# A fused attention, scan and feed-forward kernel: register values of the FFN's loops kept for a loop body, and rotated queries and keys signalled bank by bank

## The chip, the cores and the metric

The kernel runs on one core of one Trainium2 chip. The metric is the device time of one launch in microseconds; lower is better. A core has a matmul engine (TensorE, PE in the profile), a vector engine (VectorE, DVE), a scalar engine (ScalarE, ACT), a general engine (GpSimd, POOL) and a queue that issues transfers (SyncE, SP). Each runs its own instruction stream; they meet through semaphores.

## The reference

Four blocks are added one after another to a stream `x` of 2 x 1024 tokens of 128 features, each on the layer norm of `x`: a linear attention, the FFN block, a bidirectional RWKV scan, and the FFN block again with the same weights. The change lies in the FFN block alone, which has two layers:

```python
def _layer(x, wqkv, qs, ksc, wo, lg, lb, w1, b1, w2, b2):
    h = shift_token(x)
    q, k, v = jnp.split(h @ wqkv, 3, axis=-1)          # 8 heads of 64
    q = l2norm(q) * qs
    k = l2norm(k) * ksc
    q, k = rotary_xpos(q, k)
    o = local_attention(q, k, v)                        # windows of 64, one back
    x = x + o @ wo
    h = layernorm(shift_token(x)) * lg + lb
    a, g = jnp.split(h @ w1 + b1, 2, axis=-1)
    return x + (a * gelu(g)) @ w2 + b2
```

## The kernel before

`ffn` is called twice (`call` 0 and 1). A tile is 128 tokens of each of the two sequences (`b` = 0 and 1), and both layers run over the same 8 places, so there are `NG` = 16 tiles. The work on tile g is spread over four stages in four successive slots: projection, norms and rotation (`on1`); scores and softmax (`on2`, tile g-1); values, output projection and layer norm (`on3`, tile g-2); hidden layer, GELU and the way down (`on4`, tile g-3). The last stage's result goes back into `y0`, where the second layer reads it.

Each engine runs `slots`, which calls its `stage` once per slot: slots 0 to 3 are written out with whole numbers, slots 4 to 15 are a loop of six passes with two slots each, whose slot number is a register value, and slots 16 to 18 are written out again. The order inside a slot is a hand-written list of `run(...)` lines at the end of each engine's `stage`. Nothing plans it.

Engines wait by `w(eng, name, value)` (L1045), which calls `at_least` (its wait is L96): a semaphore of the FFN must have reached `G0 * PER[name] + value`. In the loop that total is an expression of the slot number. So are many addresses: `known` (L1037) wraps a value in `snap`. The values it names are the layer's place in the QKV weights (`layer1`), the place in the rotation tables (`tab1`), the tile's place (`at3`, `at4`), and the columns of scales and biases (`col_g`, `col_b`, `col_b2`, `cols_b1`). `build` sets `nc.disable_value_cache = True` at its start (L86), and every use of such an expression computes it anew in the engine's registers.

The places that the text speaks of, in a slot:

- TensorE: `project` (L1138) computes queries and keys into PSUM banks 0 and 1 (`qk_bank`), then values into `v_bank`. For b=0 all three come first in the slot; for b=1 the first two come after `turn_p(1)` and the third later. Before the first two it waits for `qk_rotated`: VectorE must have read the same two banks of the pass before. The third waits for `affine` (`hn`, b=0) or `hid_done`. Then come `hidden` (L1257), `similar` (L1155 to L1167), `turn_p` (L1190), `attend` (L1210), `turn_qk` (L1178), `out_proj` (L1224), `take_mean_off` (L1235), `variance` (L1240) and `down` (L1267).
- VectorE: `rotate(b, k)` reads bank k twice (L1441, L1442) and multiplies by two table rows; only the second instruction of k=1 signals `qk_rotated`. `normalise_mid` (L1490, L1492) makes `hn`; `give_out` (L1509) writes the tile's result to `y0`; L1427 copies values, L1462 inverts the softmax sums.
- ScalarE: squares of q and k (L1310), three GELUs (L1376), the norms (L1315 to L1322), softmax (L1332), copies, `c_sq` (L1345), and `v_inv` (L1353).
- GpSimd: `sum_halves` (L1560) adds the two rotated halves after `qk_rotated`; `scale_qk` (L1566) and `scale_probs` (L1573) scale.
- SP: the copies of `v_nat` to `v_mix` (L1091) and the weight loads of the second layer.

Of the kernel before, what the change touches and what calls it, by code (L numbers as in the profile page):

```python
# [37 lines left out]
ALU = mybir.AluOpType  # L38
# [926 lines left out]
def ffn(nc, t_in, sb, ps, S, call, y0, y_done, ident, centre, mean, identB, eps_col, cols, at_least,  # L965
# [8 lines left out]
    with ExitStack() as stack:  # L974
# [8 lines left out]
        h = s("h", [P, 2, B, P])  # L983
# [61 lines left out]
        def w(eng, name, value):  # L1045

            total = G0 * PER[name] + value
            at_least(eng, S[name], total)

        PER = dict(edge_in=1, h_in=2, qk_done=4, qkv_done=2, qk_squared=4, v_out=2, v_mixed_0=16, v_mixed_1=16, ss_in=2, ss_clipped=2, ss_log=2,  # L1050
                   qk_inv=2, qk_rotated=2, qk_summed=2, qk_normed=2, qk_turned=4, q_out=2, k_out=2, sim_done=4,
                   max_done=4, exp_done=4, sum_inv=2, p_normed=2, p_turned=4, p_out_lo=2, p_out_hi=2, pv_done=2,
                   o_out_0=1, o_out_1=1, wo_done=1, mid_done=1, h2_in=2, centred=1, squared=1, var_done=1,
                   var_log=1, var_inv=1, normed=1, affine=1, h2_edge=1, hid_mm=3, gelu_done=3, hid_done=3, w2_done=1)
# [12 lines left out]
        with nc.Block() as block:  # L1067
            @block.sync
            def _(sp):
                def load_wo(l):  # L1070
                    sp.dma_start(wo[:, :, :], t_in["wo"][l].rearrange("(c p) n -> p c n", p=P))\
                        .then_inc(S["ld_wo"], 16)

                def load_w1(l):
                    sp.dma_start(w1[:, :], t_in["w1"][l]).then_inc(S["ld_w1"], 16)

                def load_w2(l):
                    full = HID // P
                    sp.dma_start(w2[:, 0:full, :], t_in["w2"][l, 0:full * P, :]
                                 .rearrange("(c p) n -> p c n", p=P)).then_inc(S["ld_w2"], 16)  # L1080
                    sp.dma_start(w2[0:HC[-1][1], full, :], t_in["w2"][l, full * P:HID, :]).then_inc(S["ld_w2"], 16)

                load_wo(0)
                load_w1(0)
                load_w2(0)

                def stage(g, par):
                    w(sp, "v_out", 2 * g + 2)
                    w(sp, "pv_done", 2 * g - 2)
                    for rows, src in ((slice(0, WIN), par), (slice(WIN, P), 1 - par)):  # L1090
                        sp.dma_start(v_mix[rows, par], v_nat[rows, src]).then_inc(S[f"v_mixed_{par}"], 16)  # L1091

                last = NT + 2
                for g in range(4):
                    stage(g, g % 2)
                with sp.Fori(2, last // 2) as pair:
                    stage(sp.snap(pair * 2), 0)
                    stage(sp.snap(pair * 2 + 1), 1)
                w(sp, "wo_done", NT)
                sp.wait_ge(S["ld_wo"], 16 * (2 * call + 1))  # L1100
                load_wo(1)
                w(sp, "hid_mm", 3 * NT)
                sp.wait_ge(S["ld_w1"], 16 * (2 * call + 1))
                load_w1(1)
                w(sp, "w2_done", NT)
                sp.wait_ge(S["ld_w2"], 32 * (2 * call + 1))
                load_w2(1)
                with sp.Fori(last // 2, NG // 2) as pair:
                    stage(sp.snap(pair * 2), 0)
                    stage(sp.snap(pair * 2 + 1), 1)  # L1110


            @block.tensor
            def _(pe):
                def stage(g, par, on1, on2, on3, on4):
# [9 lines left out]
                    def project(b, parts=(0, 1, 2)):  # L1125
                        if b == 0:
                            w(pe, "h_in", 2 * g + 2)
                        if 0 in parts:
                            w(pe, "qk_rotated", 2 * g + b)
                        for k in parts:  # L1130
                            bank = (*qk_bank, v_bank)[k]
                            if k == 2:
                                w(pe, "v_out", 2 * g + b)
                                if b == 0:
                                    w(pe, "affine", g - 2)
                                else:
                                    w(pe, "hid_done", 3 * g - 6)
                            last = pe.matmul(bank[:, :], h[:, par, b, :],  # L1138
                                             wqkv_flat[:, bass.ds(layer1 + k * INNER, INNER)],
                                             start=True, stop=True)  # L1140
                            last.then_inc(S["qkv_done" if k == 2 else "qk_done"], 1)
# [263 lines left out]
            def _(dve):  # L1405
                def stage(g, par, on1, on2, on3, on4):
# [22 lines left out]
                    def rotate(b, k):  # L1429
                        if k == 0:  # L1430
                            w(dve, "qk_turned", 4 * g + 2 * b - 2)
                        w(dve, "qk_squared", 4 * g + 2 * b + k + 1)
                        x = qk_bank[k][:, :].rearrange("p (h d) -> p h d", d=DH)
                        x_turned = qk_bank[k][:, :].rearrange("p (h t d) -> p h t d", t=2, d=DH // 2)[:, :, ::-1, :]
                        ra = rot_a[:, b, k * INNER:(k + 1) * INNER].rearrange("p (h d) -> p h d", d=DH)
                        rb = rot_b[:, b, k * INNER:(k + 1) * INNER].rearrange("p (h d) -> p h d", d=DH)

                        def tab(i):
                            return rot_flat[:, bass.ds(tab1 + i * NT * DH, DH)].unsqueeze(1)\
                                .to_broadcast([P, HEADS, DH])  # L1440
                        dve.tensor_tensor(ra, x, tab(k), ALU.mult)  # L1441
                        last = dve.tensor_tensor(rb.rearrange("p h (t d) -> p h t d", t=2), x_turned,  # L1442
                                                 tab(2 + k).rearrange("p h (t d) -> p h t d", t=2), ALU.mult)
                        if k == 1:
                            last.then_inc(S["qk_rotated"], 1)

                    def norms(b, g):
                        w(dve, "qk_squared", 4 * g + 2 * b + 2)
# [88 lines left out]
            def _(pool):  # L1537
                def stage(g, par, on1, on2, on3, on4):
                    if on2:
                        g2, par2 = g - 1, 1 - par  # L1540
                        own_t = known(pool, g2 % NT * WIN)

                    def edge():
                        w(pool, "sim_done", 4 * g2 - 4)
                        pool.wait_ge(S["set_up"], 4 * (call + 1))
                        pool.tensor_copy(upper[:, par2, WIN:P], mask[:, bass.ds(own_t, WIN)])\
                            .then_inc(S["edge_in"], 1)

                    if on1:
                        at1 = known(pool, g % NT * P)  # L1550

                    def take_in():
                        w(pool, "qkv_done", 2 * g - 2)
                        w(pool, "qk_normed", 2 * g - 1)
                        shifted(pool, h[:, par], y0, at1, S["h_in"])
                        w(pool, "h_in", 2 * g + 2)

                    def sum_halves(b, g):
                        w(pool, "qk_rotated", 2 * g + b + 1)
                        pool.tensor_tensor(rot_b[:, b, :], rot_a[:, b, :], rot_b[:, b, :], ALU.add)\  # L1560
                            .then_inc(S["qk_summed"], 1)

                    def scale_qk(b, g):
                        w(pool, "qk_summed", 2 * g + b + 1)
                        w(pool, "qk_inv", 2 * g + b + 1)
                        pool.tensor_tensor(rot_a[:, b, :].rearrange("p (h d) -> p h d", d=DH),  # L1566
                                           rot_b[:, b, :].rearrange("p (h d) -> p h d", d=DH),
                                           qk_scale[:, b, :].unsqueeze(2).to_broadcast([P, 2 * HEADS, DH]), ALU.mult)\
                            .then_inc(S["qk_normed"], 1)

                    def scale_probs(b, m):
                        w(pool, "sum_inv", 2 * m + b + 1)
                        pool.tensor_tensor(prob[:, b], prob[:, b],  # L1573
                                           p_inv[:, b, :].unsqueeze(2).to_broadcast([P, HEADS, P]), ALU.mult)\
                            .then_inc(S["p_normed"], 1)

                    run(on1, (take_in,))
                    run(on2, (edge,))
                    run(on3, (scale_probs, 1, g - 2))
                    run(on2, (sum_halves, 1, g - 1), (scale_qk, 1, g - 1))  # L1580
                    run(on1, (sum_halves, 0, g))
                    run(on2, (scale_probs, 0, g - 1))
                    run(on1, (scale_qk, 0, g))
# [275 lines left out]
```

## Time and profile before

| | before |
|---|---|
| median of 3 runs | 1232.46 us (1231.82 to 1232.66) |
| the profiled execution | 1230.38 us, its span 1228.6 us |
| mean granted TensorE clock | 0.956 of full speed |
| busy share PE / DVE / ACT / POOL | 88% / 68% / 67% / 48% |
| first FFN call, slots | about 353 to 736 us |
| second FFN call, slots | about 834 to 1220 us |

A row of the page gives busy time, its share of the span and the number of instructions. In the waits, the line that waited stands left of the arrow and what released it right. "PEld" is TensorE's weight load, and a `q` behind an engine's name (`DVEq`) is its sequencer: register operations (FUSED_REGOPS, ALU_OP) and waits by themselves (EVENT_SEMAPHORE) stand there and do not count as busy.

### The profile page before, as it was taken

The page shows a single profiled execution, that of the slowest core. Times are in us where ns is not written, and L with a number is a line of the kernel's source. Part 1 is how long each engine was busy: PE and PEld are TensorE (multiplying, and loading weights), DVE is VectorE, ACT ScalarE, POOL GpSimd, SP SyncE. Part 2 cuts the span into 40 slices and gives each one's busy share as a digit, 9 for nine tenths or more (in the row PEclk, how much of TensorE's full clock was granted, in tenths as well). Part 3 has the DMA queues.
Part 4 walks back from the last instruction along what each step waited for, and adds up shares of the span by engine and source line. Part 5 has one row for each costly group of instructions (what it writes and reads, how often), then busy time and mean ns, then how long its engine had stood idle before and what let it go on. Part 6 is the DMA issues. An engine that isn't in the chain of part 4 may idle for free. (4 is left out here: it accounts for less than half of the span.)

```text
span 1228.6 us, 36185 instructions
## 1 busy us (share of the span) xinstructions
PE 1075.1 (88%) x12472; PEld 738.3 (60%) x12472; DVE 836.3 (68%) x1458; ACT 827.6 (67%) x2301; POOL 586.5 (48%) x477
## 2 busy tenths in 40 slices
PE   8789999999968999999999866466899999999975
PEld 3377774767725667667676642122577666676664
DVE  3467775757836777777877636764787777777753
ACT  5445554545536888888888855833888888888873
POOL 2534432334726656556565501233656566565640
PEclk9989999999989999999999998777999999999998
DMA  2694332321011101002010000000101001110001
GB/s 85 151 240 117 52 60 38 52 35 23 2 30 31 36 19 35 17 17 60 17 34 17 18 2 16 0 26 17 36 19 37 17 24 36 34 34 17 21 15 35
DMA packets 31253, 48.37 MB, mean 39 GB/s; under 512 B 4196, under 2 KB 19512, under 8 KB 30904
## 3 DMA queue, kind: packets, MB, share of 16 engines
q1 hardware_dynamic: 31160, 47.09, 17.1%
q8 instruction: 63, 1.03, 0.4%
q14 instruction: 30, 0.25, 0.1%
HBM read 22.96 MB, written 7.34 MB: 25 GB/s over the span
## 5 line engine op out<-in xcount | busy, mean ns | idle before, releaser
L1138 PE MATMUL bank<-wqkv,h 128*128 (+1 forms) x384 | 204.1, 647 | 31.2 <-DVE rot_b L1442 19.4
L1566 POOL TENSOR_TENSOR rot_a<-rot_b,qk_scale 128x1024 f32<-128x1024 f32 x64 | 121.8, 1904 | 147.2 <-ACT qk_scale L1322 147.0
L1332 ACT ACTIVATE prob<-bank,neg_max 128x128 f32<-128x128 f32 x512 | 180.6, 385 | 11.2 <-DVE neg_max L1456 10.4
L1573 POOL TENSOR_TENSOR prob<-prob,p_inv 128x1024 f32<-128x1024 f32 x64 | 121.4, 1897 | 116.2 <-DVE p_inv L1462 116.2
L1560 POOL TENSOR_TENSOR rot_b<-rot_a,rot_b 128x1024 f32<-128x1024 f32 x64 | 151.0, 2359 | 17.0 <-DVE rot_b L1442 16.8
L466 POOL TENSOR_TENSOR feat_k<-x_ext 128x504 f32<-128x504 f32 x56 | 67.0, 1196 | 137.3 <-PE bank L766 137.2
L1138 PEld LDWEIGHTS bank<-wqkv,h 128*128 128x128 f32 x384 | 67.1, 200 | 104.0 <-issue 86.8
L1332 ACT ACTIVATION_READ_ACCUMULATOR prob<-bank,neg_max 128x1 f32 x512 | 114.8, 224 | 0.0
L1257 PE MATMUL bank<-hn,w 128*128 128x256 f32 (+1 forms) x384 | 95.2, 401 | 11.8 <-DVE hn L1492 11.8
L1310 ACT ACTIVATE qk_sq<-bank 128x512 f32<-128x512 f32 x128 | 72.7, 635 | 42.0 <-PE bank L1138 28.1
L902 DVE SCALAR_TENSOR_TENSOR sq_diag<-sq,square 128x512 f32<-128x512 f32 x64 | 62.3, 974 | 53.9 <-ACT sq L870 53.5
L854 ACT ACTIVATE f_main<-bank,square 128x512 f32<-128x512 f32 x56 | 38.5, 687 | 89.6 <-PE bank L778 89.6
L1441 DVE TENSOR_TENSOR rot_a<-bank,rot 128x512 f32<-128x512 f32 x128 | 88.1, 688 | 14.2 <-ACT qk_sq L1310 11.5
L1257 PEld LDWEIGHTS bank<-hn,w 128*128 128x128 f32 (+1 forms) x384 | 71.8, 189 | 41.0 <-issue 14.9
L1442 DVE TENSOR_TENSOR rot_b<-bank,rot 128x512 f32<-128x512 f32 x128 | 87.0, 680 | 0.1
L1035 ACT ACT_TABLE_LOAD x64 | 82.1, 1283 | 1.2
L1456 DVE TENSOR_REDUCE neg_max<-bank 128x4 f32<-128x512 f32 x128 | 81.8, 680 | 0.0
L1427 DVE COPY v_nat<-bank 128x512 f32<-128x512 f32 x64 | 44.2, 691 | 50.1 <-PE bank L1138 49.9
L1210 PEld LDWEIGHTS bank<-probT,v_mix 128*64 128x64 f32 x1024 | 52.3, 137 | 42.1 <-ACT oT L1382 24.7
L1210 PE MATMUL bank<-probT,v_mix 128*64 128x64 f32 x1024 | 66.3, 228 | 12.7 <-ACT probT L1368 9.9
L1450 DVE TENSOR_REDUCE ss<-qk_sq 128x16 f32<-128x1024 f32 x64 | 77.3, 1207 | 0.0
L1190 PE MATMUL bank<-square,prob 128*128 128x128 f32 x512 | 69.7, 279 | 4.2 <-POOL prob L1573 1.0
(176 smaller groups left out, 2822.2 us busy)
## 6 DMA issues: line engine op xcount, KB each, us to landing
v_mix<-v_nat SPq DMA_DIRECT2D x64, 256.0 KB, 3.5
parts_dram<-part SPq DMA_DIRECT2D x16, 384.0 KB, 6.2
q_stack<-parts_dram SPq DMA_DIRECT2D x48, 128.0 KB, 4.7
k_stack<-parts_dram SPq DMA_DIRECT2D x48, 128.0 KB, 7.3
rot<-in_rot SPq DMA_DIRECT2D x2, 1024.0 KB, 5.9
wqkv<-in_wqkv SPq DMA_DIRECT2D x1, 1536.0 KB, 14.3
w<-in_w SPq DMA_DIRECT2D x4, 341.0 KB, 3.4
x_tok<-in_x SPq DMA_DIRECT2D x4, 256.0 KB, 3.9
```

The source lines that it names most:

```text
L1035: f(*args)
L1138: last = pe.matmul(bank[:, :], h[:, par, b, :], wqkv_flat[:, bass.ds(layer1 + k * INNER, INNER)], start=True, stop=True)
L1210: last = pe.matmul(m_bank[sub * DH:(sub + 1) * DH, pr * P + half * WIN:pr * P + (half + 1) * WIN], vals[:, slot, b, hd * DH:(hd + 1) * DH] ...
L1257: last = pe.matmul(hid_bank[c][0:m, k * BP:(k + 1) * BP], w1[:, k * HID + c0:k * HID + c0 + m], hn[:, :], start=True, stop=True, skip_grou ...
L1332: last = act.activation(prob[:, b, hd, :], sim_bank[half][:, hh * P:(hh + 1) * P], ACT.Exp, bias=neg_max[:, b, half, hh:hh + 1], accum_out ...
L1441: dve.tensor_tensor(ra, x, tab(k), ALU.mult)
L1442: last = dve.tensor_tensor(rb.rearrange("p h (t d) -> p h t d", t=2), x_turned, tab(2 + k).rearrange("p h (t d) -> p h t d", t=2), ALU.mult)
L1450: dve.tensor_reduce(ss[:, b, 0, :], qk_sq[:, :].rearrange("p (h d) -> p h d", d=DH), AX.X, ALU.add).then_inc(S["ss_in"], 1)
L1456: dve.tensor_reduce(neg_max[:, b, half, :], sim_bank[half][:, :].rearrange("p (h n) -> p h n", n=P), AX.X, ALU.max, negate=True).then_inc( ...
L1560: pool.tensor_tensor(rot_b[:, b, :], rot_a[:, b, :], rot_b[:, b, :], ALU.add)\
L1566: pool.tensor_tensor(rot_a[:, b, :].rearrange("p (h d) -> p h d", d=DH), rot_b[:, b, :].rearrange("p (h d) -> p h d", d=DH), qk_scale[:, b ...
L1573: pool.tensor_tensor(prob[:, b], prob[:, b], p_inv[:, b, :].unsqueeze(2).to_broadcast([P, HEADS, P]), ALU.mult)\
```

## The change

Two things, both in `ffn`. The value cache is off as before while SyncE's instructions are built, and on for the instructions of the other four engines: a computed expression stays in a register for the loop body and is taken from there at its next use. And each `rotate(b, k)` now signals `qk_rotated`, four times per tile instead of two; `project` waits before each of the first two banks for that bank alone; `sum_halves` waits for both.

```diff
-                   qk_inv=2, qk_rotated=2, qk_summed=2, ...
+                   qk_inv=2, qk_rotated=4, qk_summed=2, ...
...
             @block.sync
             def _(sp):
+                nc.disable_value_cache = True
+
...
                     stage(sp.snap(pair * 2 + 1), 1)
+                nc.disable_value_cache = False
...
                         if b == 0:
                             w(pe, "h_in", 2 * g + 2)
-                        if 0 in parts:
-                            w(pe, "qk_rotated", 2 * g + b)
                         for k in parts:
                             bank = (*qk_bank, v_bank)[k]
-                            if k == 2:
+                            if k < 2:
+                                w(pe, "qk_rotated", 4 * g + 2 * b - 1 + k)
+                            else:
                                 w(pe, "v_out", 2 * g + b)
...
                         dve.tensor_tensor(ra, x, tab(k), ALU.mult)
-                        last = dve.tensor_tensor(rb.rearrange("p h (t d) -> p h t d", t=2), x_turned,
-                                                 tab(2 + k).rearrange("p h (t d) -> p h t d", t=2), ALU.mult)
-                        if k == 1:
-                            last.then_inc(S["qk_rotated"], 1)
+                        dve.tensor_tensor(rb.rearrange("p h (t d) -> p h t d", t=2), x_turned,
+                                          tab(2 + k).rearrange("p h (t d) -> p h t d", t=2), ALU.mult)\
+                            .then_inc(S["qk_rotated"], 1)
...
                     def sum_halves(b, g):
-                        w(pool, "qk_rotated", 2 * g + b + 1)
+                        w(pool, "qk_rotated", 4 * g + 2 * b + 2)
```

## Rows read from the trace of the kernel before

**Rows 1.** The page, part 1: busy time, share of the span, instructions.

```profile
PE 1075.1 (88%) x12472; PEld 738.3 (60%) x12472; DVE 836.3 (68%) x1458; ACT 827.6 (67%) x2301; POOL 586.5 (48%) x477
```

**Rows 2.** Busy us by stretch: loop slots, then the opening of call 0.

```profile
core 0: us, PE busy (x) PEld busy (x) DVE busy (x) ACT busy (x) POOL busy (x), PEclk, DMA share, GB/s
434.00:698.00 264.00, 252.81 (x2940) 183.18 (x2932) 204.75 (x358) 220.65 (x697) 157.79 (x106) 1.00 0.11 27
350.00:434.00 84.00, 69.23 (x704) 43.84 (x707) 56.60 (x94) 54.03 (x176) 48.11 (x35) 0.92 0.11 26
```

**Rows 3.** Waits from 434 to 698 us: us in total, times, longest.

```profile
ACT probT L1368 <- PE bank L1190: 15.0, 12, 1.4
...
DVE y L1509 <- PE bank L1267: 11.7, 12, 1.1
...
PE bank L1138 <- DVE rot_b L1442: 3.9, 11, 0.7
```

**Rows 4.** Timeline of PE: start us, us, first projection of three slots.

```profile
406.21 1.98 PE L1138 MATMUL bank<-wqkv,h 128*128 128x512 f32 x4
...
427.34 0.70 PE L1138 MATMUL bank<-wqkv,h 128*128 x1
...
669.82 0.69 PE L1138 MATMUL bank<-wqkv,h 128*128 x1 [0.40 <-DVE rot_b L1442]
```

**Rows 5.** Sequencers by line: duration ns min/median/max, first and last start.

```profile
L96 PEldq FUSED_REGOPS  x55: 42/55/70, 492.3 to 513.1; - x55
...
L96 PEldq EVENT_SEMAPHORE  x24: 51/51/51, 408.4 to 425.7; - x24
...
L1492 DVEq FUSED_REGOPS  x48: 133/140/151, 428.5 to 1152.5; - x48
...
L1376 ACTq FUSED_REGOPS  x72: 112/112/122, 431.8 to 1157.3; - x72
...
L1138 PEldq FUSED_REGOPS  x144: 100/112/128, 427.0 to 1163.1; - x144
```

**Rows 6.** Timeline of a loop slot; in brackets the idle before.

```profile
513.70 0.48 DVE L1509 SCALAR_TENSOR_TENSOR y<-bank,cols,y 128x256 f32 x1 [0.99 <-PE bank L1267]
...
516.26 0.43 DVE L1490 TENSOR_TENSOR bank<-bank,v_inv 128x256 f32<-128x256 f32 x1 [0.67 <-ACT v_inv L1353]
517.09 0.54 DVE L1492 TENSOR_SCALAR hn<-bank,cols 128x256 f32<-128x256 f32 x1 [0.40 <-DVE bank L1490]
...
517.84 1.12 PE L1138 MATMUL bank<-wqkv,h 128*128 x2 [0.18 <-DVE hn L1492]
518.80 2.75 PE L1257 MATMUL bank<-hn,w 128*128 128x256 f32 x12
...
521.91 0.48 ACT L1376 ACTIVATE gel<-bank,cols 128x256 f32<-128x256 f32 x1 [0.39 <-DVE hid L1501]
```

**Rows 7.** Timeline of slot 3, written out with whole numbers.

```profile
407.35 0.43 DVE L1490 TENSOR_TENSOR bank<-bank,v_inv 128x256 f32<-128x256 f32 x1 [0.61 <-ACT v_inv L1353]
...
407.82 0.55 DVE L1492 TENSOR_SCALAR hn<-bank,cols 128x256 f32<-128x256 f32 x1
...
409.44 2.75 PE L1257 MATMUL bank<-hn,w 128*128 128x256 f32 x12
...
412.23 0.48 ACT L1376 ACTIVATE gel<-bank,cols 128x256 f32<-128x256 f32 x1 [0.39 <-PE bank L1257]
```

**Rows 8.** Waits from 350 to 430 us, and from 830 to 912 us.

```profile
PE bank L1138 <- DVE rot_b L1442: 6.2, 4, 3.3
...
PE bank L1138 <- DVE rot_b L1442: 6.3, 4, 3.4
```

**Rows 9.** Timeline of slots 0 and 1.

```profile
358.77 0.68 DVE L1442 TENSOR_TENSOR rot_b<-bank,rot 128x512 f32<-128x512 f32 x1
359.37 0.68 DVE L1441 TENSOR_TENSOR rot_a<-bank,rot 128x512 f32<-128x512 f32 x1
359.97 0.68 DVE L1442 TENSOR_TENSOR rot_b<-bank,rot 128x512 f32<-128x512 f32 x1
...
360.70 1.22 PE L1138 MATMUL bank<-wqkv,h 128*128 128x512 f32 x1 [3.27 <-DVE rot_b L1442]
...
377.13 1.12 PE L1138 MATMUL bank<-wqkv,h 128*128 128x512 f32 x2 [1.85 <-DVE rot_b L1442]
```

More of the change, by code:

```diff
@@ L1050, in ffn @@
         PER = dict(edge_in=1, h_in=2, qk_done=4, qkv_done=2, qk_squared=4, v_out=2, v_mixed_0=16, v_mixed_1=16, ss_in=2, ss_clipped=2, ss_log=2,
-                   qk_inv=2, qk_rotated=2, qk_summed=2, qk_normed=2, qk_turned=4, q_out=2, k_out=2, sim_done=4,
+                   qk_inv=2, qk_rotated=4, qk_summed=2, qk_normed=2, qk_turned=4, q_out=2, k_out=2, sim_done=4,
                    max_done=4, exp_done=4, sum_inv=2, p_normed=2, p_turned=4, p_out_lo=2, p_out_hi=2, pv_done=2,
```

## The prediction

> **What bounds the kernel now.** I read the page's totals first [rows 1], then the stretches [rows 2]: TensorE is the fullest engine, and in the loop of the first FFN call, 434 to 698 us, it is busy 252.81 of 264.00 us at full clock. No other engine is above 221 us there. A busy matmul row overlaps the next one, so I went on to the waits of that stretch [rows 3]. TensorE's own waits are short, but its data comes round a ring: scaled attention weights, ScalarE, VectorE, and TensorE again. The slots (one pass of `stage`) show the period: between the projections at 427.34 and 669.82 there are 11 slots, 242.48 / 11 = 22.04 us each [rows 4].
>
> The most useful comparison lies inside this same trace. `slots` writes slots 0 to 3 out with whole numbers; slot 3 runs everything that a loop slot runs, with constants for addresses and totals. It took 427.34 - 406.21 = 21.13 us [rows 4], 0.91 less than a loop slot. The loop slots differ from it by register instructions: in one of them TensorE's queue made 55 wait totals by a fused register operation of 55 ns median [rows 5]; slot 3 has 24 plain semaphore waits of 51 ns in their place [rows 5].
>
> Where do they delay anything? Only where they stand behind the wait that ends last. Follow the ring [rows 6, 7]. In the loop L1490 starts at 516.26 and L1492 at 517.09, 0.83 later, with 0.40 idle, although L1490 takes only 0.43; two fused operations of 140 ns (48 for the 24 loop slots) make the addresses of its two columns [rows 5]. In slot 3 the same two starts are 407.35 and 407.82, 0.47 apart: 0.36 less. From the first hidden matmul to the third GELU it is 521.91 - 518.80 = 3.11 us in the loop and 412.23 - 409.44 = 2.79 in slot 3: 0.32 less, where a 112 ns operation, a short one and a total precede each GELU [rows 5]. The projection that waits for `hn` (517.84) has a 112 ns operation too [rows 5]. These three places are on the ring: v_inv, normalise, hidden, GELU, softmax of b=0, weights scaled by GpSimd, mean off, softmax of b=1, v_inv.
>
> **Part A: values kept in registers (PE, ACT, DVE, POOL; loop slots only).** Nothing is removed from the arithmetic of tiles, and no DMA moves; SP keeps recomputing, so its queue is as before. What goes is the second and later computing of one expression. On TensorE the loop body of a slot waits for some 60 totals, but they are some 30 different expressions by my count of the code; the three projection addresses serve twice, VectorE's four table addresses twice, and a quotient such as g4//8 is shared by five or so addresses. The first use still computes. So:
> - L1492: the quotient exists or is shared, so I take half of 2 x 140 ns, 0.14 us less per slot. Bounds 0 and 0.36 (slot 3).
> - Third GELU: the quotient exists, so half of 112 ns, and a little of the total: 0.08. Bounds 0 and 0.32.
> - The `hn` projection on TensorE: 112 ns halved, 0.05. Bounds 0 and 0.11.
> - [...] On TensorE that is 51 ns against 55, near nothing; I allow 0.02 at each of four places of the ring, 0.08. [...]
> Together 0.35 us per slot. There are 12 loop slots in each of two calls: 24 x 0.35 = 8.4 us. The bound above is slot 3's length, 24 x 0.91 = 21.8 us. [...] I choose 0.35, nearer the lower half, since most address expressions on the ring are used once. The saved operations elsewhere (rotations, table addresses) I cost at nothing: VectorE's instruction ahead of them runs 0.68 us and covers them.
>
> What is late next if the ring shortens? TensorE idles 0.4 us before the first projection [rows 4], waiting for the last rotation, which itself starts after the give-out L1509 with its 0.99 idle [rows 6]. Here part B comes in.
>
> **Part B: one signal per bank.** It adds one semaphore update to a VectorE instruction per pair, and one wait to TensorE before the second bank's matmul; that wait stands behind 0.86 us of matmul of the first bank, so its register operation is hidden, and nothing else is queued behind it but the projection itself. GpSimd's sum waits for the same instruction as before (two signals of two).
> - Loop slots: the first bank's matmul no longer waits for the last rotation. But the third projection still waits for `hn`: 517.84 is the start after `hn`, with 0.18 idle after the first two [rows 6]. So the gain is 0 now, and it keeps the 0.35 of part A from being lost in the rotation wait, which summed to 3.9 us in 11 slots [rows 3]. Bounds 0 and 24 x 0.3 = 7 us.
> - Opening slots 0 to 2: there is nothing else to do, and the wait is naked: 6.2 us in four waits in the first call, 6.3 in the second [rows 8]. In slot 0 the last rotation of bank 0 ends at 358.77 + 0.68 = 359.45 and that of bank 1 at 359.97 + 0.68 = 360.65 [rows 9], and TensorE sits until 360.70. It could start 1.2 us earlier. The second bank then waits only for an event that comes during the first bank's matmul. ScalarE's squares, the norms and the turned queries follow, so slot 0 hands on the 1.2. In slot 1 (377.13, 1.85 idle [rows 9]) ScalarE's softmax of b=0 follows the same rotations on VectorE and does not come earlier, so I take 0.4 of 1.2; in slot 2 likewise 0.4. Sum 2.0 us per call, 4.0 in all. Bounds: 0, and three pairs, 3.6 per call, 7.2.
>
> **Sum.** 8.4 + 4.0 = 12.4 us. The profiled execution took 1230.38 us (span 1228.6 and 1.8 around it), so 1218.0; the median of the three runs is 2.1 above it, so the forecast is 1220.
>
> [...] Address operations stand between a wait's end and the instruction: 0.40 us idle at L1492 [rows 5, 6]. [...]
>
> **Rivals.**
> - *R1, the register work is covered (25%).* The queues run ahead, or the operations on the ring are all first uses and stay as long as they are. For it: nearly all table and total operations lie beside running tiles, and L1490's wait isn't touched. Against: 0.36 and 0.32 us at two places that slot 3 doesn't have. Only part B's 4 us is left: 1228. [...]
> - *R2, nearly like constants (13%).* If shared parts are most of each address, a loop slot comes close to slot 3, with the opening gain: 24 x 0.75 + 4 = 22 us, so 1210.
> [...]
> - *R4, the change does not do what it says (5%):* the cache finds no equal expressions and the opening wait is replaced at once by ScalarE's: within 0.2%, 1232.
>
> **How the numbers follow.** The forecast case, 9 to 17 us, has 45%. With R1 and R2 that is 83%, and the range for eight in ten reaches from R2's end, 1208, over the forecast to R1's end, 1232 (R1 with a smaller opening gain); R3 is left out. A kernel like this can be told from no change beyond about 0.2%, 2.5 us. Faster by more than that: 45 + 13 + most of R1 (22) = 80%. Within: 3 of R1 and R4's 5 = 8%. Slower: R3, 12%.
>
> **What would show it.** Right: register operations at L96 on TensorE fall from 55 a slot to some 30, with semaphore instructions in their stead; the idle at L1492 falls from 0.40 to about 0.25; GELU comes 3.0 us after the first hidden matmul; loop slots last 21.7; the first projection's rotation wait vanishes and that of `hn` grows; in slot 0 the projection of b=1 starts at 359.4 on the old clock. Wrong: slots still at 22.0 with the idle at L1492 shorter (another ring), fused operations split into more and longer strings, a block of register instructions at the top of the slot on VectorE, or a loop shorter than 21.2 us (then TensorE's own queue was the bound, not the ring).

## The result and the profile after

The changed kernel takes **1203.32 us** (median of 4 runs, 1201.86 to 1205.88), the kernel before beside it 1232.56 us (1231.82 to 1235.02). The ratio is 0.9762, 95% interval 0.9738 to 0.9785: 29 us faster, where the prediction had 12 and a range that ended at 1208. The profiled execution took 1202.24 us, its span is 1200.5.

The page, its span and part 1:

```profile
span 1200.5 us, 34157 instructions
PE 1060.9 (88%) x12472; PEld 734.6 (61%) x12472; DVE 833.1 (69%) x1458; ACT 826.4 (69%) x2301; POOL 583.7 (49%) x477
```

The window of slots 4 to 14 (start:end, us; busy us and instructions of PE, PEld, DVE, ACT, POOL; granted TensorE clock; DMA share; GB/s):

```profile
427.00:659.00 232.00, 230.84 (x2689) 168.40 (x2685) 188.60 (x332) 202.34 (x643) 145.56 (x100) 1.00 0.11 29
```

The tile instructions are as many as before on each engine [rows 1], 29180 in the five rows together; 2028 others are gone (36185 to 34157). The sequencers' register operations and waits are among the 7005 instructions of before, and the 4977 now, that no row holds. In the window TensorE is busy in all but 1.2 us.

The first projections of slot 3, 4 and 15 on TensorE (start us, busy us), which answer to [rows 4]:

```profile
406.53 0.70 PE L1141 MATMUL bank<-wqkv,h 128*128 128x512 f32 x1
...
427.65 0.70 PE L1141 MATMUL bank<-wqkv,h 128*128 x1
...
658.72 0.70 PE L1141 MATMUL bank<-wqkv,h 128*128 x1
```

The 11 loop slots between the last two take 231.07 us, **21.01 each** where it was 22.04. Slot 3, written out with whole numbers, takes 21.12, as before: a loop slot is now shorter than the slot that the prediction held for its floor.

One loop slot of the changed kernel, the places of [rows 6] first (in brackets the idle before):

```profile
469.79 3.06 PE L1141 MATMUL bank<-wqkv,h 128*128 x6
469.82 0.42 ACT L1356 ACTIVATE v_inv<-v_log 128x256 f32<-128x256 f32 x1
470.38 0.43 DVE L1492 TENSOR_TENSOR bank<-bank,v_inv 128x256 f32<-128x256 f32 x1 [0.72 <-ACT v_inv L1356]
471.05 0.54 DVE L1494 TENSOR_SCALAR hn<-bank,cols 128x256 f32<-128x256 f32 x1 [0.24 <-DVE bank L1492]
472.69 2.75 PE L1260 MATMUL bank<-hn,w 128*128 128x256 f32 x12
475.58 0.47 ACT L1379 ACTIVATE gel<-bank,cols 128x256 f32<-128x256 f32 x1 [0.32 <-DVE hid L1503]
477.71 0.31 ACT L1321 ACTIVATE ss<-ss,eps_col 128x16 f32<-128x16 f32 x1
478.05 0.31 ACT L1325 ACTIVATE qk_scale<-ss,eps_col 128x16 f32<-128x16 f32 x1
...
483.59 1.90 POOL L1575 TENSOR_TENSOR prob<-prob,p_inv 128x1024 f32<-128x1024 f32 x1 [0.87 <-DVE p_inv L1464]
486.49 0.60 PE L1238 MATMUL bank<-h,square 128*128 128x256 f32 x2
487.13 0.38 ACT L1348 ACTIVATE c_sq<-bank 128x256 f32<-128x256 f32 x1 [0.29 <-PE bank L1238]
```

The same steps of the kernel before, at the three places that [rows 6] does not hold:

```profile
502.07 0.31 ACT L1318 ACTIVATE ss<-ss,eps_col 128x16 f32<-128x16 f32 x1
502.50 0.31 ACT L1322 ACTIVATE qk_scale<-ss,eps_col 128x16 f32<-128x16 f32 x1
...
508.10 1.90 POOL L1573 TENSOR_TENSOR prob<-prob,p_inv 128x1024 f32<-128x1024 f32 x1 [1.00 <-DVE p_inv L1462]
511.16 0.60 PE L1235 MATMUL bank<-h,square 128*128 128x256 f32 x2
511.88 0.38 ACT L1345 ACTIVATE c_sq<-bank 128x256 f32<-128x256 f32 x1 [0.28 <-PE bank L1235]
```

From start to start, before and after: both steps of the normalise 0.83, 0.67; `hn` to the first hidden matmul 1.71, 1.64; first hidden matmul to third GELU 3.11, 2.89; `ss` to `qk_scale` 0.43, 0.34; GpSimd's scaling of the weights of b=0, over their turning on TensorE, to the mean off 3.06, 2.90; mean off to its square 0.72, 0.64. That is 0.16 + 0.07 + 0.22 + 0.09 + 0.16 + 0.08 = 0.78 of the 1.03 us that a slot lost. The rest is in smaller steps, each near what one slot differs from the next. Not every step of the ring lost something: ScalarE's eight exponentials of a softmax, from the first one's start to the start of its next instruction, take 2.75 us before and after.

TensorE's sequencer in that slot at L96 (count, ns min/median/max), and the address operations over the whole run:

```profile
L96 PEldq EVENT_SEMAPHORE  x15: 51/51/51, 472.2 to 489.3; - x15
L96 PEldq ALU_OP  x14: 32/32/36, 470.0 to 487.6; - x14
L96 PEldq FUSED_REGOPS  x9: 37/42/51, 472.0 to 490.2; - x9
```

```profile
L1494 DVEq FUSED_REGOPS  x24: 144/146/158, 428.8 to 1128.4; - x24
L1379 ACTq FUSED_REGOPS  x72: 46/52/116, 431.8 to 1133.2; - x72
L1141 PEldq FUSED_REGOPS  x72: 46/51/110, 427.3 to 1129.2; - x72
```

Fused operations for totals fell from 55 a slot to 9 on this queue. They were **not** replaced one for one by semaphore instructions, as the prediction had it: 15 of those are there. With the ALU operations, 38 stand at this line where 61 stood (55 fused and 6 ALU operations). At the normalise one operation of 146 ns is left of two of 140 (48 in the 24 loop slots, now 24); at the GELUs the median fell from 112 to 52 ns; at the projections 144 of 112 ns became 72 of 51 [rows 5]: six a slot, one for each projection that `project` issues, became three, so each of the three addresses is made once and serves twice.

What TensorE waits for in the opening, 350 to 430 us (sum us, times, longest):

```profile
PE bank L1141 <- DVE rot_b L1445: 2.7, 2, 2.1
```

It was 6.2 us in four [rows 8]. And where the projection of slot 0's b=1 stands:

```profile
356.08 4.37 PE L1141 MATMUL bank<-wqkv,h 128*128 128x512 f32 x6 [3.24 <-POOL h L1064]
362.53 4.54 PE L1141 MATMUL bank<-wqkv,h 128*128 128x512 f32 x6 [2.08 <-DVE rot_b L1445]
...
371.57 3.39 PE L1141 MATMUL bank<-wqkv,h 128*128 128x512 f32 x6
376.94 2.32 PE L1141 MATMUL bank<-wqkv,h 128*128 128x512 f32 x4 [0.66 <-DVE rot_b L1445]
```

The first projection of the call starts at 356.08 here and at 353.23 in the kernel before, so everything carries 2.85 us from stages that the diff doesn't touch. Less that, slot 0's projection of b=1 starts at 359.68 on the old clock (it was 360.70), slot 1's at 374.09 (377.13).

The three opening slots take 16.22, 18.23 and 18.52 us before and 15.49, 17.07 and 17.89 after (second call 16.35, 18.28, 18.53 and 15.59, 17.29, 17.89). Not all of that can be put down to the signals. TensorE is busy 10.78 of 16.22 us in slot 0 of the kernel before. The mean granted clock of slot 1 is 0.91 before and 0.96 after, that of slot 0 is 0.70 and 0.72. Only slot 2, at 1.00 in both, is free of it: 0.63 us less.

**The span in pieces**, each from the start of a slot's first projection. Before: 353.23 to the first call; slots 0 to 2 52.97; slot 3 21.13; eleven loop slots 242.48; slot 15 to the second call's slot 0 164.66; there slots 0 to 2 53.15 and eleven loop slots 242.57; from slot 15 on 77.26. After, the differences: +2.85, -2.51, 0, -11.41, -0.08, -2.37, -10.57, -4.02: -28.1 with slot 3 of the second call, the spans' difference. Each of the two pieces that begin with a slot 15 holds one loop slot, about 1 us less. So the loop gives about 24 us and the opening slots 4.9; the rest is other stages, up and down.

### The profile page after: what moved, and what is told of

Same layout as the page of the kernel before. It is cut to its first block and busy times, and to the rows that moved or that the text cites. A ratio compares the mean times of both kernels' runs of the same rounds, so it can differ in the third digit from the quotient of the medians.

```text
span 1200.5 us, 34157 instructions
## 1 busy us (share of the span) xinstructions
PE 1060.9 (88%) x12472; PEld 734.6 (61%) x12472; DVE 833.1 (69%) x1458; ACT 826.4 (69%) x2301; POOL 583.7 (49%) x477
## 3 DMA queue, kind: packets, MB, share of 16 engines
q8 instruction: 62, 1.02, 0.4%
## 5 line engine op out<-in xcount | busy, mean ns | idle before, releaser
L1141 PE MATMUL bank<-wqkv,h 128*128 (+1 forms) x384 | 199.5, 632 | 15.0 <-POOL h L1064 6.6
L1562 POOL TENSOR_TENSOR rot_b<-rot_a,rot_b 128x1024 f32<-128x1024 f32 x64 | 150.9, 2358 | 17.1 <-DVE rot_b L1445 17.1
L1452 DVE TENSOR_REDUCE ss<-qk_sq 128x16 f32<-128x1024 f32 x64 | 77.3, 1208 | 0.0
L1181 PE MATMUL bank<-square,rot_a 128*128 128x128 f32 x512 | 69.9, 281 | 8.0 <-POOL rot_a L1568 8.0
```

The costliest lines, as they stand in the source:

```text
L1141: last = pe.matmul(bank[:, :], h[:, par, b, :], wqkv_flat[:, bass.ds(layer1 + k * INNER, INNER)], start=True, stop=True)
L1452: dve.tensor_reduce(ss[:, b, 0, :], qk_sq[:, :].rearrange("p (h d) -> p h d", d=DH), AX.X, ALU.add).then_inc(S["ss_in"], 1)
```

## The experiments

Twelve kernels. None leaves out part of the computation. In all of them I read the same four things from the starts of the first projections, so one table serves (us, profiled executions; "opening" is slots 0 to 2 of the first and second call, "loop slot" the mean of the eleven from 4 to 15 in each; the ratio is to the kernel before in the same series, with its interval, where it was timed in rounds):

| kernel | opening | loop slot | span | median | ratio |
|---|---|---|---|---|---|
| before | 52.97, 53.15 | 22.04, 22.05 | 1228.6 | 1232.56 | 1 |
| after | 50.46, 50.78 | 21.01, 21.09 | 1200.5 | 1203.32 | 0.9762 (0.9738 to 0.9785) |
| cache_only | 53.17, 53.38 | 21.01, 21.09 | 1205.1 | 1207.6 | 0.9787 (0.9742 to 0.9831) |
| bank_only | 49.23, 50.41 | 21.98, 22.02 | 1223.1 | 1232.33 | 0.9982 (0.9961 to 1.0004) |
| bank_totals | 49.26, 50.81 | 21.45, 21.49 | 1210.0 | 1215.33 | 0.9856 (0.9809 to 0.9903) |
| bank_addresses | 52.05, 50.85 | 21.59, 21.63 | 1216.5 | 1218.09 | 0.987 (0.9825 to 0.9915) |
| bank_pe | 52.09, 51.11 | 21.64, 21.66 | 1227.0 | 1222.66 | 0.9919 (0.9893 to 0.9946) |
| bank_act | 50.60, 50.46 | 21.51, 21.65 | 1215.9 | 1217.69 | 0.9895 (0.9862 to 0.9927) |
| bank_dve | 48.91, 50.64 | 21.77, 21.80 | 1218.7 | 1222.0 | 0.9936 (0.9898 to 0.9973) |
| hn_anew | 49.42, 50.79 | 21.17, 21.27 | 1205.6 | 1207.42, one run | - |
| gelu_anew | 49.43, 50.43 | 21.20, 21.25 | 1209.7 | 1211.8, one run | - |
| rotate_anew | 50.31, 50.44 | 21.03, 21.12 | 1205.7 | 1207.44, one run | - |
| bank_written_out | 48.92, 50.34 | 20.58, 20.58 | 1187.3 | 1188.82 | 0.9658 (0.9626 to 0.9691) |
| written_out_only | 53.25, 53.20 | 20.58, 20.58 | 1196.7 | 1197.49 | 0.9705 (0.9686 to 0.9725) |

Whole spans differ by several us from stages outside the FFN loop (from slot 15 of the second call to the end it is 72.9 to 81.0 us among these kernels), so the loop slot is the measure; it repeats within 0.02 between kernels with the same loop, and within 0.14 between the two calls. The granted clock in the eleven loop slots is 1.00 in every kernel of the table. The medians come from four series, in which the kernel before took 1232.56, 1234.45, 1231.19 and 1232.82 us; across them go by the ratios.

### One part of the change alone

**cache_only**: the kernel before, with the two lines on SP's queue.

```diff
             def _(sp):
+                nc.disable_value_cache = True
...
                     stage(sp.snap(pair * 2 + 1), 1)
+                nc.disable_value_cache = False
```

> Registers kept, but one signal for both banks as before. The changed kernel has loop slots of 21.0 us where before had 22.0. Theory 1 (the register work at every wait of the ring is what the loop lost, and the two parts are nearly additive): loop slots about 21.3, opening slots as before (16.2, 18.2, 18.5), time about 1215. Theory 2 (the ring can only shorten if the rotation wait is also gone; without the bank signals it binds again): loop slots 21.6 or more, time 1222 or more. Theory 3 (the bank signals bring most of it): time about 1228.

**bank_only**: the changed kernel without `nc.disable_value_cache = False`, so that no engine keeps values.

> One signal per bank, value cache off everywhere as before. Theory 1: only the opening slots gain, 2.5 us per call as in the changed kernel (15.5, 17.1, 17.9), loop slots stay at 21.9 to 22.0, time about 1227. Theory 3: loop slots shorten by 0.5 or more, time 1215 or less.

Measured: the parts add up and hardly meet. The registers alone give the whole shorter loop slot (21.01) and nothing in the opening; the kernel with the bank signals alone has openings 3.7 and 2.7 us shorter, the clock's part included, and a loop slot shorter by 0.06 and 0.04. Of the times expected, `cache_only` beat its own (21.3 us per slot, 1215) and `bank_only` missed its own (1227). TensorE's waits in the loop of `bank_only`, 434 to 660 us:

```profile
PE bank L1140 <- DVE hn L1493: 4.7, 10, 0.6
...
PE bank L1212 <- ACT probT L1370: 4.1, 11, 0.4
```

The wait for the rotation (3.9 us in 11 slots, [rows 3]) is gone, and two others have grown in its place: that for `hn` from 0.9 us (in 264 us of the loop before) to 4.7 (in 226), and that of the product with the values (`attend`) for the copied weights (`probT`) from 1.4 to 4.1. In `cache_only`, with the old signal, TensorE's waits from 430 to 690 us are these two, both of the loop's end:

```profile
PE bank L1260 <- DVE hn L1495: 1.6, 1, 1.6
PE bank L1213 <- ACT probT L1371: 1.5, 1, 1.5
```

The rotation wait went away without the bank signals. In the slots read, the last rotation starts 3.20 us behind the first matmul of the way down before (511.60 to 514.80) and 2.67 us behind it in `cache_only` (466.47 to 469.14); 0.43 of these 0.53 us lie ahead of the give-out between the two, 0.10 behind it.

As for the times, the 5.5 us by which `bank_only`'s span is shorter don't show in its median, which is 2.1 us under that of the kernel before in the same series: its runs went from 1224.93 to 1236.8 and the interval of its ratio holds 1. So its end-to-end gain is not settled. Nor is what the signals add to kept values: the intervals of the changed kernel and of `cache_only` overlap. Only the shorter opening slots are seen.

### Totals against addresses

**bank_totals**: no kept values but for what `w`, which makes a total and waits for it, computes.

```diff
         def w(eng, name, value):
             total = G0 * PER[name] + value
+            nc.disable_value_cache = eng is nc.sync
             at_least(eng, S[name], total)
+            nc.disable_value_cache = True
```

> Bank signals, and the cache on only while a wait total is computed; addresses are computed anew at each use. Theory A (the totals of waits carry most of the loop's gain, since they stand at every point of the ring): loop slots about 21.3, time about 1211. Theory B (as predicted: addresses at L1492, the GELU and the projection carry it): loop slots about 21.8, time about 1223.

**bank_addresses**: the reverse. The changed kernel, with the totals of the waits made anew each time.

```diff
         def w(eng, name, value):
             total = G0 * PER[name] + value
+            was = nc.disable_value_cache
+            nc.disable_value_cache = True
             at_least(eng, S[name], total)
+            nc.disable_value_cache = was
```

> Bank signals, and the cache on for addresses only; every wait total is computed anew. Theory A (totals): loop slots about 21.7, time about 1220. Theory B (addresses): loop slots about 21.2, time about 1208, with the idle before the hn instruction down to 0.24 as in the changed kernel.

Measured against `bank_only`: totals alone 0.53 us per slot, addresses alone 0.39; 0.92 of the 0.97 that both give. The totals, which the prediction had at 0.08, are the larger half; their 21.45 us per slot lies between what the two theories gave them (21.3 and 21.8). First `bank_totals`, then `bank_addresses`, VectorE's two steps and the third GELU behind its hidden matmuls:

```profile
470.02 0.43 DVE L1493 TENSOR_TENSOR bank<-bank,v_inv 128x256 f32<-128x256 f32 x1 [0.44 <-ACT v_inv L1357]
470.86 0.54 DVE L1495 TENSOR_SCALAR hn<-bank,cols 128x256 f32<-128x256 f32 x1 [0.41 <-DVE bank L1493]
472.56 2.75 PE L1261 MATMUL bank<-hn,w 128*128 128x256 f32 x12
...
475.56 0.48 ACT L1380 ACTIVATE gel<-bank,cols 128x256 f32<-128x256 f32 x1 [0.32 <-DVE hid L1504]
```

```profile
472.17 0.43 DVE L1495 TENSOR_TENSOR bank<-bank,v_inv 128x256 f32<-128x256 f32 x1 [0.81 <-ACT v_inv L1359]
472.85 0.55 DVE L1497 TENSOR_SCALAR hn<-bank,cols 128x256 f32<-128x256 f32 x1 [0.25 <-DVE bank L1495]
474.50 2.75 PE L1263 MATMUL bank<-hn,w 128*128 128x256 f32 x12
...
477.48 0.47 ACT L1382 ACTIVATE gel<-bank,cols 128x256 f32<-128x256 f32 x1 [0.39 <-DVE hid L1506]
```

The two steps stand 0.84 apart with totals kept and 0.68 with addresses kept (0.83 before, 0.67 after): that term is addresses alone. The third GELU comes 3.00 and 2.98 after the first hidden matmul (3.11 before, 2.89 after): half and half. TensorE's L96 in one slot, first `bank_totals`, then `bank_addresses`:

```profile
L96 PEldq EVENT_SEMAPHORE  x19: 51/51/51, 492.9 to 509.2; - x19
L96 PEldq ALU_OP  x9: 32/32/32, 493.4 to 509.0; - x9
L96 PEldq FUSED_REGOPS  x6: 37/42/61, 490.1 to 510.0; - x6
```

```profile
L96 PEldq FUSED_REGOPS  x56: 42/55/60, 490.0 to 511.4; - x56
```

56 operations at 55 ns are 3.1 us of this queue; 19 + 9 + 6 at their medians are 0.97 + 0.29 + 0.25 = 1.5 us. A kept total does more than swap a 55 ns operation for a 51 ns one: of the 34 operations left at L96 only 19 are waits by themselves, so the other waits have no instruction of their own.

### One engine alone

The changed kernel, with values kept on one engine only. For the other three:

```diff
+                nc.disable_value_cache = True
                 slots(act, stage)
+                nc.disable_value_cache = False
```

**bank_pe** keeps them on TensorE:

> Bank signals, and the cache on for TensorE alone. Loop slots were 22.0 us before and 21.03 in the changed kernel. Ring theory (every engine's register work counts only where it stands between a released wait and its instruction on the ring, so the engines' shares add up to 0.95): TensorE's places are the projection after hn, the start of turn_p and of attend: about 0.3 of it, loop slots 21.7, time about 1225. Queue theory (TensorE's sequencer, which spends most on register operations, 4.3 us per slot, is the bound by itself): loop slots 21.2 or less, time about 1211.

**bank_act** on ScalarE:

> Bank signals, and the cache on for ScalarE alone. Ring theory: ScalarE's places are the third GELU, the norms, the copies and c_sq: about 0.35 of the 0.95, loop slots 21.65, time about 1224. Queue theory: no change from the kernel with bank signals only, loop slots 22.0.

**bank_dve** on VectorE:

> Bank signals, and the cache on for VectorE alone. Ring theory: VectorE's places are L1490 and the hn instruction: about 0.2 to 0.3 of the 0.95, loop slots 21.75, time about 1226. Queue theory: no change, loop slots 22.0. If one engine alone brought the whole 0.95, that engine would be the bound and the ring theory falls.

Measured against `bank_only`, first and second call: TensorE 0.34 and 0.35 us per slot, ScalarE 0.47 and 0.37, VectorE 0.21 and 0.22. They sum to 1.02 and 0.94, where the three with GpSimd give 0.97 and 0.93. The shares add, as the ring theory says that work at different places of one ring does; if one engine's queue were the bound, one of the three would have given it all. GpSimd was not run alone; the sums leave it nothing beyond what a slot scatters. `bank_pe`'s profiled execution, with the longest span of these, had a granted clock of 0.943 and spent 81.0 us from slot 15 of the second call to its end; the clock in its loop slots is 1.00.

### One place alone

Values kept everywhere, but made anew inside one function, by the same two lines at its start and end.

**hn_anew**, in `normalise_mid`:

> The changed kernel, but the two instructions of normalise_mid (L1490 and L1492 of before) compute their totals and addresses anew. This measures the first term of the prediction alone (0.14 us per slot). Ring theory: the idle before the hn instruction goes from 0.24 back to 0.40 and every loop slot grows by that, from 21.03 to about 21.2, all else shifted. Cover theory: the idle returns, the slots stay at 21.03.

**gelu_anew**, in `gelu`:

> The changed kernel, but the three GELUs compute totals and addresses anew. The second term of the prediction alone (0.08 us per slot). Ring theory: from the first hidden matmul to the third GELU 2.89 goes back to 3.11 and the slots grow by 0.22, to about 21.25. Cover theory: slots stay at 21.03.

**rotate_anew**, in `rotate`:

> The changed kernel, but the rotations on VectorE compute totals and table addresses anew: the longest register operations of all (up to 0.27 us each, eight a slot), but behind VectorE instructions of 0.68 us and off the ring. Ring theory: slots stay at 21.03 within 0.05. Count theory (time follows how many register operations a slot has, wherever they stand): about 1.5 us more sequencer time per slot on VectorE, slots 21.3 or more.

Measured: the normalise is worth 0.17 and 0.18 us per slot, the GELUs 0.19 and 0.16, the rotations 0.03 and 0.03. The idle times are back where they were, first in `hn_anew`, then in `gelu_anew`, where the third GELU is 3.11 us behind the first hidden matmul again:

```profile
471.50 0.54 DVE L1495 TENSOR_SCALAR hn<-bank,cols 128x256 f32<-128x256 f32 x1 [0.39 <-DVE bank L1493]
```

```profile
471.63 2.75 PE L1260 MATMUL bank<-hn,w 128*128 128x256 f32 x12
...
474.74 0.47 ACT L1380 ACTIVATE gel<-bank,cols 128x256 f32<-128x256 f32 x1 [0.39 <-DVE hid L1505]
```

The rotations are the control. `rotate_anew` has far more and long register operations there, first row, than the changed kernel, second row:

```profile
L1445 DVEq FUSED_REGOPS  x192: 46/123/268, 432.4 to 1151.3; - x192
```

```profile
L1444 DVEq FUSED_REGOPS  x48: 57/158/268, 431.5 to 1133.1; - x48
```

At this line alone 144 more in 24 slots, six per slot at some 123 ns, 0.7 us of the queue. Over VectorE's whole queue, in slots 6 and 7 of the first call, fused operations rise from 17 to 34 a slot and from 1.4 to 3.7 us, and the slot is 0.03 us longer. That VectorE's running instruction (0.68 us) covers them is the prediction's reading, and this fits it. So at these places what an operation costs was set by where it stands, not by how long it is.

### No registers in the slots

**bank_written_out** and **written_out_only**: the changed kernel without kept values, and the kernel before, both with slots 4 to 15 written out.

```diff
-            with eng.Fori(2, NG // 2) as pair:
-                stage(eng.snap(pair * 2), 0, True, True, True, True)
-                stage(eng.snap(pair * 2 + 1), 1, True, True, True, True)
+            for g in range(4, NG):
+                stage(g, g % 2, True, True, True, True)
```

> Bank signals, and all 19 slots written out with whole numbers: no register operation at all in a slot, nearly double the instructions in memory for TensorE. Theory 1 (the changed kernel's loop has already reached what constants give): all middle slots 21.0 to 21.13 as slot 3, time about 1203, within 3 us of the changed kernel. Theory 2 (a remainder of register work, 45 sequencer operations per slot on TensorE, still costs): slots 20.7 or less, time about 1195. Theory 3 (code that runs once must be fetched and is late): slots above 21.5.

> The kernel before with all 19 slots written out, one signal for both banks as before. With bank signals the same took 20.58 us in each middle slot and 1188.8 us. If the bank signals do nothing in the middle slots even at the shortest ring: slots 20.58, opening slots as before (16.3, 18.2, 18.5), time 1193 to 1195. If the rotation wait is what comes next: slots 20.8 or more, time 1198 or more.

Measured: 20.58 us per slot in both, whatever the signals, a little under what had been expected of `bank_written_out` (20.7). The first projections of slots 4 and 15 in `bank_written_out`, and its window between them:

```profile
427.12 0.70 PE L1139 MATMUL bank<-wqkv,h 128*128 128x512 f32 x1
...
653.47 0.70 PE L1139 MATMUL bank<-wqkv,h 128*128 128x512 f32 x1
```

```profile
427.00:653.00 226.00, 226.00 (x2658) 167.14 (x2654) 187.25 (x330) 200.91 (x638) 145.37 (x99) 1.00 0.13 31
```

TensorE has no idle left in that window. Against the loop of the kernel before, all the register work costs 22.04 - 20.58 = 1.46 us per slot, and keeping values gets 1.03 of it back. In the 1.46 lies the loop's own branch too, once in two slots (12 in the two calls of the kernel before, 208 ns median on TensorE's queue, L1024); no run separates it. The longer code costs the slots nothing that shows: the page's two instruction queues moved 2.06 MB in `bank_written_out` and 1.28 in the kernel before, and its slots are the shortest. Slot 3 is 21.1 us in this kernel too, though slots 4 to 15 with the same code shape take 20.58: it was never a steady slot. `bank_written_out` takes 1188.82 us, 3.4% less than the kernel before, and beats both versions. `written_out_only` was timed in another series; by the ratios (0.9705 and 0.9658) it takes 0.5%, about 6 us, longer, and came out above the 1193 to 1195 us that were expected. In the traces the openings differ by 7.2 us (4.33 in the first call, 2.86 in the second), part of it by the clock: slot 0 of the first call has a mean granted clock of 0.69 in `written_out_only` and 0.80 in `bank_written_out`. At the shortest ring, then, the bank signals still give nothing in the loop.

## Why the prediction was wrong

**What held.** Register work on the ring was the cost, the queue of TensorE was not the bound, and the change won by it. The term at L1492 was 0.14 with the idle falling to about 0.25: it fell to 0.24, and `hn_anew` has it at 0.17. From `hn` to the first hidden matmul, with the `hn` projection (0.05) between them, it is 0.07 less; the projection alone was not measured. The saved operations at the rotations were costed at nothing, covered by a running instruction: 0.03.

**What came out right by luck.** The opening was 2.0 us per call, and 2.5 and 2.4 were measured. But its pieces were 1.2, 0.4 and 0.4 for slots 0, 1 and 2, and the slots gave 0.73, 1.16 and 0.63 (second call 0.76, 0.99, 0.64). Slot 0 fell short, and slot 1 gave more than twice its term, where the granted clock rose from 0.91 to 0.96, which no term held.

**What failed: the sum of part A**, 0.35 us per slot against 1.03 (11 slots: 11.41 us in the first call). It failed in two steps.
- *"On TensorE that is 51 ns against 55, near nothing; I allow 0.02 at each of four places of the ring, 0.08."* Totals alone give 0.53 us. Slot 3's 24 semaphore instructions were read as what stands in for 55 fused operations, and their durations compared one to one. But 24 are not 55: the other waits had no instruction of their own. Both counts stood in [rows 5]; the forecast compared only the durations. No run shows its 0.02 at a place of the ring, nor a wait instruction for each total kept: with totals alone kept a slot has 19 at L96 on TensorE's queue, and in the changed kernel 15. The GELU's term, 0.08, measured 0.16 to 0.19, and its step shrank by about as much with totals kept (0.11) as with addresses kept (0.13).
- *"These three places are on the ring."* Only these three, which have an address, got a price of their own. In the rows above, steps of the ring elsewhere lost time too: `ss` to `qk_scale` 0.09, the scaled weights over their turning to the mean off 0.16, the mean off to its square 0.08. They were in the forecast only as the four totals at 0.02.

**The bounds.** The upper end was slot 3's length, 0.91 per slot. That took slot 3 for a steady slot without registers, which `bank_written_out` disproves: 1.46 was there to be had by writing the loop out. The test would have been to see whether slot 3 is bound by the ring at all; it stands next to the opening slots, and keeps its 21.1 us whatever is done to the slots behind it. The range ended at 1208 by this wrong bound.

**Part B in the loop** was to keep "the 0.35 of part A from being lost in the rotation wait". `cache_only` gets the same 21.01 without it: with values kept, the last rotation came earlier by itself (3.20 us behind the way down before, 2.67 then). As a mechanism this step falls; it carried no number of its own.

**The signs.** "A loop shorter than 21.2 us (then TensorE's own queue was the bound, not the ring)" came true with 21.01, but not what it was to show: `bank_pe` keeps values on TensorE alone and gets 0.34 of the 0.97. The wait for `hn` grew in `bank_only`; in the changed kernel TensorE shows no wait for it in slots 4 to 14 of the first call.

**The rivals.** R2 came nearest in size, 24 x 0.75 + 4 against about 24 x 1.0 + 4.9, but by shared parts of addresses alone, where totals were the larger half. R1, the work is covered, would have left the loop slot at 22.04, and neither `bank_dve` nor `bank_act` should gain; they gain 0.21 and 0.47 us per slot. `rotate_anew` is the case in which it held: 2.3 us a slot more of fused operations on VectorE's queue, and a slot 0.03 us longer. R3, slower: no loop slot got longer, and the sign that the prediction names, a block of register instructions at the top of VectorE's slot, does not show ahead of the first step of the normalise (L1490 before, L1492 in the changed kernel), which starts 0.56 after `v_inv` does in the slot shown, 0.58 before; none stands at the line where `known` wraps a value (L1039) either. R4 falls with the 46 fused operations that are gone.

**Left open.** Which single places on TensorE make up its 0.35 us was not tried. Nor was what binds a slot at 20.58: TensorE shows no idle there, but its rows overlap (in `bank_written_out` the projections' row runs from 447.70 to 450.54, the hidden matmuls' begins at 450.38), so that a shorter ring would give nothing more is not shown. How much of the opening's gain is the signals' and how much the clock's is open as well. Among kernels with the same bank signals the opening of the first call takes 48.9 to 52.1 us, and the ends of this range go with the granted clock. Over slots 0 to 2, first `bank_dve` at 0.93, then `bank_pe` at 0.85 (columns as in [rows 2]):

```profile
355.01:403.92 48.91, 39.73 (x417) 24.30 (x417) 33.15 (x53) 28.88 (x104) 29.91 (x22) 0.93 0.13 34
355.25:407.34 52.09, 44.22 (x416) 25.61 (x416) 33.25 (x53) 28.77 (x104) 29.99 (x22) 0.85 0.13 31
```

With one signal slot 0 takes 16.2 to 16.8 us at 0.69 or 0.70, with bank signals 14.8 to 15.7 at 0.69 to 0.72; slot 2 takes 18.5 and 17.9 at 1.00. There the signals gain at like clock. Slot 1 takes 17.8 to 18.3 us at 0.91 to 0.92 with one signal; with bank signals 16.5 at 1.00, about 17.1 at 0.96, and 18.5 at 0.89 (but 17.8 at 0.87 in the second call of `bank_pe`), so its gain may be the clock's in large part. Whether the shorter wait itself changes the clock was not tried.

## What to carry to other kernels

Where a loop's data goes round a ring of engines, count every released wait on the ring, and for each what the queue still does between the release and the next tile instruction: totals as well as addresses, counts as well as durations. A slot written out with whole numbers inside the same trace is a good comparison for one place, but its length is a bound for the loop only if it is a steady slot; the surest measure is the loop written out. Here writing the loop out beat keeping values in registers (20.58 against 21.01 us per slot), and the finer signals paid only in the slots that fill the pipeline (0.63 us in slot 2 at like clock, against 0.06 and 0.04 in a loop slot of `bank_only`). There, look at the granted clock before a gain is put down to the signals.

## What was not expected of the hardware

Register work of 32 to 268 ns an operation, none of it counted as busy (the page's rows of the kernel before hold 29180 of its 36185 instructions), made (with the loop's branch) 1.46 of 22.04 us of a slot in which TensorE looked 96% busy [rows 2]. The three engines' shares added up within 0.05 us (0.34 + 0.47 + 0.21 against 0.97), and the whole 1.46 is more than the idle that TensorE's rows showed, (264.00 - 252.81) / 12 = 0.93 us per slot: here a busy TensorE row held slack that a shorter ring took away. And the same kind of operation cost nearly nothing at one place (six at some 123 ns, 0.03 us) and its full length at another (one of 140 ns at the normalise, 0.16 us between the starts).
